# First layer of a two-layer graph network on one core: from steps of one group of edge tiles to steps of two, with another order of work on VectorE and ScalarE

### What is the reference?

```python
def layer0(x, src, dst, W1, b1, W2, b2, W3, b3):
    h = x @ W1 + b1
    e = concatenate([h[dst], h[src] - h[dst]], axis=-1)
    m = relu(relu(e @ W2 + b2) @ W3 + b3)
    return relu(segment_max(m, dst, num_segments=6250))

def layer1(X, dst_of_rows, cols, edge_weight, W, b):   # rows = src, cols = dst
    AX = segment_sum(edge_weight[:, None] * X[cols], dst_of_rows)
    return AX @ W.T + b

x = layernorm(x + layer0(...))
x = layernorm(x + layer1(x, src, dst, edge_weight, ...))
```

### Which lines change?

The first layer goes in steps of two groups (a pair) on every engine. One-hot rows, block one-hots, counts, slots and values are made for two groups by one instruction each. The one-hot rows and the segment rows move to larger rings (edge_oh, edge_row) that lie over p_sb, so they are filled after p_tab is stored. DVE scans first in a step, then works on slots; the offsets of the chunks are added by two DVE additions instead of by PE (firsts_added and three_b go). The slots of each pair are placed in the same step, instead of once for four groups with a lag of six. ACT does the second relu first and the copy of counts last. POOL may gather three pairs ahead of the finished m1, where it was four groups. The diff, cut to its core:

```diff
-RB = 6
-AHEAD = 4
-LATE = 2
+RB = 3 * UN
+AHEAD = 3
...
-ST = SB * GT
+SLOT_STEPS = 5
+ST = 2 * GT
 NV = 6
-PERM_LAG = 6
...
-        row_bc = sb("row_bc", [P, RB, 2 * GE], U8)
+        row_bc = sb("row_bc", [P, UN, 2 * GE], U8)
         win = sb("win", [P, UN, GT, D])
         oh = sb("oh", [P, 2, GE])
         junk = sb("junk", [P, GT, P])
-        blk_oh = sb("blk_oh", [P, 2, GT, NBK], BF)
-        third = sb("third", [P, GK * NBK])
-        rows3 = sb("rows3", [P, GK, NBK + 1])
-        first_b = sb("first_b", [P, 2, GK, NBK + 1], BF)
-        _, picked = (scratch[:, k * GT * NBK:(k + 1) * GT * NBK].rearrange("p (t b) -> p t b", b=NBK) for k in range(2))
+        blk_oh = sb("blk_oh", [P, 4, GT, NBK], BF)
+        third = sb("third", [P, 2, GK * NBK])
+        rows3 = sb("rows3", [P, 2 * GK, NBK + 1])
+        first = sb("first", [P, 2 * GK, NBK + 1])
+        picked = scratch[:, 0:2 * GT * NBK].rearrange("p (t b) -> p t b", b=NBK)
...
+        edge_oh = l1(HX * D, 4 * GE).rearrange("p (r e) -> p r e", e=GE)
+        edge_row = l1(HX * D + 4 * GE, RB * GE // 2).bitcast(U8).rearrange("p (r e) -> p r e", e=2 * GE)
...
-            for g in range(G):
-                if g >= AHEAD:
-                    pool.wait_ge(m1_done, g - AHEAD + 1)
-                for j in range(GT):
-                    t = GT * g + j
-                    pool.indirect_dma_start(qg[:, g % RING, j, :], None, q_tab[:, :], IOA(ap=src_ti[:, t:t + 1], axis=0)).then_inc(q_ld[g % RING], 16)
+            for u in range(G // 2):
+                if u >= AHEAD:
+                    pool.wait_ge(m1_done, 2 * (u - AHEAD) + 2)
+                for g in (2 * u, 2 * u + 1):
+                    for j in range(GT):
+                        t = GT * g + j
+                        pool.indirect_dma_start(qg[:, g % RING, j, :], None, q_tab[:, :], IOA(ap=src_ti[:, t:t + 1], axis=0)).then_inc(q_ld[g % RING], 16)
...
-            sp.wait_ge(counted, CH)
-            for r in range(RB):
-                rows0(r)
             for b in range(HX // GT):
                 sp.wait_ge(p_ev, b + 1)
                 sp.dma_start(p_tab.rearrange("(h p) d -> p h d", p=P)[:, b * GT:(b + 1) * GT, :], p_sb[:, b * GT:(b + 1) * GT, :]).then_inc(p_st, 16)
             sp.wait_ge(p_st, 16 * (HX // GT))
             sp.wait_ge(base_ld, 32)
-            for r in range(UN):
-                windows(p_tab, r)
-
-            for g in range(G + LATE):
-                if g + UN < G:
-                    sp.wait_ge(m1_done, g + 1)
+            rows0(0)
+            for g in range(UN):
+                windows(p_tab, g)
+            for u in range(1, RB // 2):
+                rows0(u)
+
+            for v in range(G // 2 + 2):
+                if 2 * v + UN < G:
+                    sp.wait_ge(m1_done, 2 * v + 2)
                     sp.sem_inc(sp_waited, 1)
-                    windows(p_tab, g + UN)
-                if LATE <= g and g - LATE + RB < G:
-                    sp.wait_ge(run_done, g - LATE + 1)
+                    for g in (2 * v + UN, 2 * v + UN + 1):
+                        windows(p_tab, g)
+                if v >= 2 and 2 * (v - 2) + RB < G:
+                    sp.wait_ge(run_done, 2 * (v - 2) + 2)
                     sp.sem_inc(sp_waited, 1)
-                    rows0(g - LATE + RB)
+                    rows0(v - 2 + RB // 2)
...
-            def step0(i, r):
-                for part, lag in ((relu_1, 2), (relu_2, 3), (run_copy, 4), (many_copy, 2), (store, 4)):
-                    if runs(i, r - lag):
-                        part(i, r - lag)
...
+            def many_copy(i, w):
+                act.wait_ge(slot_done, pair(i, w, UN) + 1)
+                nc.scalar.activation(many[:, ds(2 * GK * pair(i, w, UN), 2 * GK)].rearrange("p (s c) -> p s c", s=2),
+                                     s_ps[0:NBK, :, MANY:MANY + GK], ACT.Copy).then_inc(many_ev, 1)
+
+            def step0(i, w):
+                for part, lag in ((relu_2, 2), (relu_1, 1)):
+                    if runs(i, 2 * (w - lag)):
+                        for h in range(2):
+                            part(i, 2 * (w - lag) + h)
+                for h in range(2):
+                    if runs(i, 2 * (w - 3)):
+                        run_copy(i, 2 * (w - 3) + h)
+                        store(i, 2 * (w - 3) + h)
+                if runs(i, 2 * (w - 1)):
+                    many_copy(i, w - 1)
...
+            def one_hot(i, w):
+                dve.wait_ge(row_ld[w % (RB // 2)], 16 * (i + w // (RB // 2) + 1))
+                if old(i, 2 * w - UN, RING):
+                    dve.wait_ge(m1_done, 2 * pair(i, w - 2) + 2)
+                a, b = 2 * w % 4, 2 * w % RB
+                V.tensor_scalar(edge_oh[:, a:a + 2, :], edge_row[:, b:b + 2, 0:GE], iota_p[:], None, ALU.is_equal).then_inc(oh_done, 1)
+
+            def block_hot(i, w):
+                a = 2 * w % 4
+                if old(i, 2 * w - UN, RING):
+                    dve.wait_ge(slot_ps, pair(i, w - 2) + 1)
+                V.tensor_tensor(blk_oh[:, a:a + 2, :, :].rearrange("p s t b -> p (s t) b"), iota_f[:, 0:NBK].unsqueeze(1).to_broadcast([P, 2 * GT, NBK]),
+                                blk_t[:, ds(2 * GT * pair(i, w), 2 * GT)].unsqueeze(2).to_broadcast([P, 2 * GT, NBK]), ALU.is_equal).then_inc(blk_done, 1)
+
+            def slots_of(i, w):
+                step = SLOT_STEPS * pair(i, w)
+                a = 2 * w % 4
+                V.tensor_scalar(third[:, :, :], s_ps[:, :, COUNT:COUNT + GK * NBK], THIRD, ROUND, ALU.mult, ALU.add).then_inc(slot_step, 1)
...
+                V.tensor_scalar(rows3[:, :, 1:], third[:, :, :].rearrange("p s (c b) -> p (s c) b", b=NBK), ROUND, float(SL), ALU.subtract, ALU.mult
...
+                V.tensor_tensor_scan(first[:, :, :].rearrange("p c b -> p (c b)"), keep[:, :, :].rearrange("p c b -> p (c b)"),
+                                     rows3[:, :, :].rearrange("p c b -> p (c b)"), 0.0, ALU.mult, ALU.add).then_inc(slot_step, 1)
+                dve.wait_ge(slot_step, step + 3)
+                for s in range(2):
+                    last = V.tensor_tensor(picked[:, GT * s:GT * (s + 1), :].rearrange("p (c t) b -> p c t b", t=CK),
+                                           s_ps[:, s, 0:GT * NBK].rearrange("p (c t b) -> p c t b", t=CK, b=NBK),
+                                           first[:, GK * s:GK * (s + 1), 0:NBK].unsqueeze(2).to_broadcast([P, GK, CK, NBK]), ALU.add)
+                last.then_inc(slot_step, 1)
+                dve.wait_ge(slot_step, step + 4)
+                V.tensor_tensor(picked[:, :, :], picked[:, :, :], blk_oh[:, a:a + 2, :, :].rearrange("p s t b -> p (s t) b"), ALU.mult).then_inc(slot_step, 1)
+                dve.wait_ge(slot_step, step + 5)
+                V.tensor_reduce(slot_t[:, ds(2 * GT * pair(i, w), 2 * GT)], picked[:, :, :], axis=AX_X, op=ALU.add).then_inc(slot_done, 1)
...
+            def slots_placed(i, w):
+                step = PERM_STEPS * pair(i, w)
+                s = w % 2
+                at = slot_t[:, ds(ST * pair(i, w), ST)]
+                dve.wait_ge(slot_done, pair(i, w) + 1)
...
-            def step0(i, r):
-                b = r - PERM_LAG
-                if runs(i, r - 1, RING):
-                    one_hot(i, r - 1)
-                if runs(i, r - 4, RING):
-                    scan(i, r - 4)
-                if runs(i, r - 2, RING):
-                    slots_of(i, r - 2)
-                if runs(i, r - 1, RING):
-                    rows_of(i, r - 1)
-                for bank in range(2):
-                    if turns(i, b - SB + 1 - bank):
-                        values_sum(i, b - SB + 1 - bank, bank)
-                if runs(i, r - 1, RING):
-                    firsts_of(i, r - 1)
-                if runs(i, r, RING):
-                    block_hot(i, r)
-                if turns(i, b):
-                    slot_thirds(i, b)
-                    slot_rows(i, b)
-                    slot_columns(i, b)
-                    slot_hots(i, b)
-                    slot_values(i, b)
-                if runs(i, b, RING):
-                    group_rows(i, b)
+                V.tensor_tensor_scan(run[:, s, :], edge_row[:, r % RB, GE:2 * GE], z_ps[:, s, :], first, ALU.mult, ALU.max).then_inc(run_done, 1)
+
+            def step0(i, w):
+                if runs(i, 2 * (w - 1), RING):
+                    dve.wait_ge(slot_ps, pair(i, w - 1) + 1)
+                if runs(i, 2 * (w - 3), RING):
+                    values_sum(i, w - 3)
+                if runs(i, 2 * (w - 2), RING):
+                    for h in range(2):
+                        scan(i, 2 * (w - 2) + h)
+                if runs(i, 2 * (w - 1), RING):
+                    slots_of(i, w - 1)
+                if runs(i, 2 * (w + 1), RING):
+                    one_hot(i, w + 1)
+                    block_hot(i, w + 1)
+                if runs(i, 2 * (w - 1), RING):
+                    slots_placed(i, w - 1)
...
+            for k in range(4):
+                values_split(k)
```

(116 more changed lines are left out.)

150 lines of the change are left out of this document (36 added, 114 removed).

### Where does the old version spend its time?

One profiled execution on the slowest core, in us unless ns is written; L12 is line 12 of the kernel. 1 busy time (PEld: TensorE's weight loads), 2 busy tenths in 40 slices (PEclk: granted clock), 3 DMA queues, 4 the chain that ended last, 5 costly groups with the idle time before them and its releaser, 6 DMA issues.

```text
span 2236.6 us, 62039 instructions
## 1 busy us (share of the span) xinstructions
PE 1825.7 (82%) x15568; PEld 1634.7 (73%) x15568; DVE 1613.1 (72%) x4450; ACT 838.9 (38%) x2385; POOL 1294.8 (58%) x1300
## 2 busy tenths in 40 slices
PE   6768787888878888788754789999999997889884
PEld 6756666666666666666633789999999997888884
DVE  5678888888787888887887545555555556888887
ACT  2523333333333333333312356666666661000003
POOL 6377777777777777777756366666666662000000
PEclk9889999999999999999965899999999999999997
DMA  4556666666666666666621578788888787888884
GB/s 129 151 157 184 177 175 178 177 180 177 171 180 176 180 179 174 180 177 176 179 71 40 177 232 250 249 264 252 253 257 251 257 259 249 261 265 268 264 269 156
DMA packets 534341, 447.34 MB, mean 200 GB/s; under 512 B 64731, under 2 KB 499383, under 8 KB 534240
## 3 DMA queue, kind: packets, MB, share of 16 engines
q1 hardware_dynamic: 342788, 208.10, 33.9%
q0 software_dynamic: 53312, 138.17, 19.6%
q10 hardware_dynamic: 138140, 100.06, 14.7%
HBM read 300.43 MB, written 145.64 MB: 199 GB/s over the span
## 4 chain that ended last, share of the span: by engine, by line
POOL 38%; PE 22%; issue 16%; SPq 13%; DMA 4%; DVE 3%; DVEq 2%; ACT 2%; ACTq 0%; POOLq 0%
POOL whole L424 34%; SPq L495 9%; PE z_ps L1461 5%; PE m_ps L1485 5%; PE z_ps L1485 4%; PE t_ps L1461 4%; PE t_ps L1485 3%; SPq L484 2%; SPq L491 2%; POOL whole L431 2%; DMA win<-xw_tab 2%; DVEq L1182 1%; ACT whole L743 1%; DMA whole<-q_tab,src_ti 1%; DVE whole L1171 1%
## 5 line engine op out<-in xcount | busy, mean ns | idle before, releaser
L424 POOL DMA_INDIRECT whole<-q_tab,src_ti x784 | 782.8, 998 | 266.8 <-issue 237.8
L441 POOL DMA_INDIRECT tab<-whole,row_at x392 | 400.0, 1020 | 242.6 <-issue 167.3
L1373 PE MATMUL m_ps<-ident,whole 128*128 128x128 f32 x1568 | 326.3, 290 | 200.0 <-DMA whole<-q_tab,src_ti 169.3
L1120 DVE TENSOR_SCALAR whole<-row_bc,node_id 128x768 f32<-128x768 uint8 x392 | 232.6, 635 | 280.9 <-DMA row_bc<-rel_tab 238.4
L1373 PEld LDWEIGHTS m_ps<-ident,whole 128*128 128x128 f32 x1568 | 242.5, 195 | 241.9 <-DMA whole<-q_tab,src_ti 129.3
L1461 PE MATMUL z_ps<-win,whole 128*128 128x128 f32 x2352 | 290.7, 281 | 34.8 <-issue 15.4
L1374 PE MATMUL m_ps<-oh,win 128*128 128x128 f32 x1568 | 310.4, 280 | 0.0
L636 ACT ACTIVATE m<-m_ps,bias 128x512 f32<-128x512 f32 x196 | 134.7, 687 | 458.3 <-PE m_ps L1374 458.3
L1461 PEld LDWEIGHTS z_ps<-win,whole 128*128 128x128 f32 x2352 | 273.8, 194 | 38.6 <-issue 27.7
L1461 PE MATMUL t_ps<-win,whole 128*128 128x128 f32 x2352 | 286.9, 279 | 6.3 <-issue 3.3
L1171 DVE TENSOR_TENSOR whole<-whole 128x384 f32<-128x384 f32 x440 | 241.3, 549 | 53.6 <-issue 38.3
(11 more groups left out here) (277 smaller groups left out, 3052.3 us busy)
## 6 DMA issues: line engine op xcount, KB each, us to landing
win<-p_tab SPq DMA_DIRECT2D x784, 64.0 KB
seg_tab<-run_e ACTq DMA_DIRECT2D x196, 256.0 KB
win<-xw_tab SPq DMA_DIRECT2D x784, 64.0 KB
whole<-tab SPq DMA_DIRECT2D x220, 200.0 KB
whole<-tab ACTq DMA_DIRECT2D x220, 200.0 KB
row_bc<-seg_row_tab SPq DMA_DIRECT2D x196, 128.0 KB
row_bc<-rel_tab SPq DMA_DIRECT2D x196, 96.0 KB
whole<-q_tab,src_ti POOLq DMA_INDIRECT x784
```

The costliest lines, as they stand in the source:

```text
L424: pool.indirect_dma_start(qg[:, g % RING, j, :], None, q_tab[:, :], IOA(ap=src_ti[:, t:t + 1], axis=0)).then_inc(q_ld[g % RING], 16)
L441: pool.indirect_dma_start(tab[:, :], IOA(ap=row_at[0:FR, k:k + 1], axis=0), fat[0:FR, k % RR, :], None).then_inc(fat_st[k % RR], 16)
L1120: last = V.tensor_scalar(pick[:, s, j, :], row_bc[:, r, 0:GK * SLOTS], node_id[:, j:j + 1], None, ALU.is_equal)
L1373: mm(m1_ps[:, s, c], lhsT=qg[:, r % RING, j, :], rhs=ident[:], start=True, stop=False)
```

### How long did it take before?

| what | value |
|---|---|
| time, median of 3 (range) | 2230.72 us (2229.99 to 2239.6) |
| profiled execution: its time, its span | 2238.38 us, 2236.6 us |
| busy over the span: PE, DVE, ACT, POOL | 82%, 72%, 38%, 58% |
| chain that ended last: POOL gathers of q_tab (L424), PE, issue | 34%, 22%, 16% |
| POOL gather of q_tab L424, 784 times | 782.8 us busy, mean 998 ns; 266.8 us idle before them, 237.8 of it issue |
| DVE scan L990, mean | 1271 ns |
| DVE product of one group's slots L917, from PSUM, 196 columns, mean | 354 ns |

### What was expected?

The prediction took GpSimd's issuing of gathers to bound the kernel where the change acts. It added 7 us for the layer's end and 4 us for stretched gathers to 2,230.7, giving about 2,241 us, range 2,224 to 2,262 in 8 of 10 cases.

### Did it help?

New time over old: 1.0186, so slower.

The kernel after took 2273.81 us (median of its runs, 2270.29 to 2280.09) against 2232.06 us for the kernel before on the same chip: a ratio of 1.0186, 95% interval 1.0169 to 1.0203. It is about 41 us slower. The forecast was 2,241 us, 2,224 to 2,262 us.

A forecast was written before the change was run, and what follows sets the result against it.

The forecast's parts named there:

- The issue of gathers on GpSimd bounds the first layer: First layer: issuing 784 gathers of 998 ns plus 0.30 us each, about 1,018 us, sets the time, not arithmetic.
- DVE's work, the reordering on ScalarE and the later start stay hidden: First layer's pair steps: DVE's 9.0 us per pair fits within 10.3 us of eight gathers; reordering and later start add nothing.
- A DVE call beside a gather stretches it; a call on 1,024 columns instead of two on 512 costs 4 us: Gathers beside L889: one 0.85 us call holds a gather longer than two of 0.48; 0.04 us a pair, 98 pairs.
- The end of the layer costs 7 us more: After the last gather: last scans wait for some 5 us of the last pair's slot work; about 7 us more.
- The way to the other side: Gathers stretched once per call, not by length: some 18 us back, less 7 at the end, 2,220 us; no separate chance.

### Why was the prediction wrong?

**The main cause.** The kernel after is 41 us slower mainly because DVE makes the one-hot rows of slots for two groups in one call of 1.22 us, where it made them in two separate calls of 0.68 us, and a GpSimd gather that starts inside such a call does not finish until 0.82 us after its end. The gathers bound the first layer, so these waits are paid nearly in full. What a gather takes above its usual 0.943 us is called stretch below; over all 784 it grew by 27.5 us (43.5 to 71.0). Made in the kernel before alone, this one merge took the time to 2261.12 us, 23 us more than the kernel before beside it (ratio 1.0111, 1.0082 to 1.0140), and the stretch grew by 25.3 us. Leaving these rows out saved 45 us in the kernel after and 20 us in the kernel before, 25 us apart; in the gathers of the traces it is 40.7 and 22.2 us, 18.5 us apart. So 18 to 25 us of the 41 are these rows' by leaving them out. Within the pair steps these rows were only left out or split back to back. That it is the call's length that costs there, and not its new place in DVE's step, is carried over from the run in the kernel before and not shown. The rest is the end of the layer, 11.5 us longer in the trace, and waits under other calls. The largest of these is in the sum of slots (12.6 us, under 0.1 us before), which now comes behind a product that reads both inputs from SBUF instead of one from PSUM; no run isolates it, and when the slots' rows were left out it fell to 6.2 us by itself.

**"The issue of gathers on GpSimd bounds the first layer" was right.** The idle time before the 784 gathers stayed 266.8 us, and GpSimd waited for PE in three places of 0.3 us between 300 and 1,100 us. DVE's load was no bound: splitting four kinds of calls in two, which gave DVE more calls, did not lengthen the kernel after (2265.84 us against 2273.81 us).

**"DVE's work, the reordering on ScalarE and the later start stay hidden" was right as far as waits by semaphore go.** DVE was put at about 9.0 us for a pair of groups; it was busy for 39.87 of 50 us (600 to 650 us), 8.2 us in the 10.3 us of eight gathers. The step missed that a DVE call lengthens a gather though no semaphore joins the two.

**"A DVE call beside a gather stretches it; a call on 1,024 columns instead of two on 512 costs 4 us" is the step that failed.** The mechanism was in the sum, but with the wrong call and the wrong size. The wrong call: the stretched gather at 607.23 us was laid to the edges' one-hot rows (a tensor_scalar that runs at 607.54), when it had started inside the slots' one-hot rows (606.94 to 607.62) and ended 0.82 us after them. Over the layer of the kernel before 5.5 us of stretch lay in the edges' rows and 29.0 us in the slots' rows. The wrong size: the stretch grew by 27.5 us (43.5 to 71.0 us), not by 4. The edges' rows, for which the 4 us were meant, went the other way when they were merged (one call of 0.76 us in the mean, put at 0.85): 3.2 us of stretch, where it had been 5.5. The merged call of the slots' rows hits nearly as many gathers (89 against 109) and holds each for longer: 0.45 us in the mean in the kernel after (39.9 / 89), 0.63 us where only this merge was made, against 0.27 us. The prediction saw that merging could cost more than it saves, and then took a round 0.04 us a pair for it that came from no row.

**"The end of the layer costs 7 us more" was right in mechanism and too small.** From the last gather to the first gather of segments the time went from 17.8 to 29.4 us, 11.5 us more. As forecast, the last scans wait for the slots of the last pair (5.3 us). What was left out is that PE adds the gathered rows of the last two groups before any older work and counts the edges of the last pair behind all of it, while DVE's step starts with a wait for that count: DVE's scans of the pair before could not start until 9.1 us after PE got the last rows (1161.58 to 1170.66). With PE's order changed for the last pair alone, the gap was 21.6 us. An estimated 1.4 us of the 11.5 is what PE lost by doing more of its work there at its lower clock, which the prediction did not have.

**The way to the other side** (a gather is stretched once for each call, so half as many calls give back 18 us) was refuted for the slots' rows: half as many calls of twice the columns cost 23 us.

**Still open.** Two back-to-back calls of 512 columns in place of one of 1,024 brought 9 us in the median, but the trace has only 1.5 us of it in the stretch and 6.7 us behind the first layer, in code that is the same; traces of one loop differ by 6 us in stretch. Whether calls set apart from each other, as before had them, would bring the 25 us back within the pair steps was not tried.

### What carries over to other kernels?

Where gathers issued by GpSimd bound a stage, DVE's load is not the only thing to add up: count which gathers start inside a long DVE call whose inputs all lie in SBUF, since a gather can wait for that call's end (89 of 89 did in the longest one here). Merging such calls to save fixed cost can lose, as the wait grows with the length. Splitting one back to back is not shown to undo it: it gave back 9 of the 41 us in the median, of which the trace has 1.5 us in the gathers. Before a stretched instruction is laid to a neighbour, line it up with every call that covers its start and check that its end follows that call's end by the same distance each time.

### What did the hardware show that was not expected?

- A gather that starts inside the slots' one-hot call ends a fixed 0.81 to 0.82 us after that call; in the kernel after the worst took 1.84 us instead of 0.94 us.
- The maximum scans with one input in PSUM, the longest DVE calls of the layer (1.28 us), stretched none of the 188 gathers that started inside them; long calls with all operands in SBUF did, the one-hot rows of slots each of 89.
- Gathers that started inside the sum of slots, a tensor_reduce of 0.56 us, were stretched (60 of 62) where it came right behind a product of two SBUF tensors. With both made in two calls, 30 of 31 were in the first sum and none of 8 in the second, and in the kernel before, where the product reads PSUM, none of 10. What holds them is open.
- Waits move: with one source of stretch removed or split, others grew (the scan of firsts from 4.2 to 9.6 us, the block one-hots from nothing to 13.4 us), since the DVE steps follow the gathers at nearly fixed distances (in the kernel after 23 gathers started 0.19 us into the slots' one-hot call and the other 66 at 0.79 to 0.87 us).
- PE's granted clock fell from 0.97 and 1.00 (600 to 650 and 950 to 1,000 us) to 0.90 in the same stretches, a mean over its two levels (2.4 GHz is 1.0, 1.2 GHz is 0.5). From 300 to 1,100 us PE's idle time for gathers came in 49 waits of up to 4.9 us, where it had been 130 of up to 2.0 us. The matmuls that add the gathered rows took 308 ns in the mean, 290 ns before. The gathers paid nothing for it, as GpSimd's idle time before them stayed 266.8 us; at the layer's end some 1.4 us (an estimate) were paid.
